# Whole-row maxima and one exponential per row of 2048 in a two-attention block

## The chip, the cores and the metric

The kernel runs on one core of one Trainium2 chip. The metric is device time in microseconds (us) of one execution. Engines: PE is TensorE, DVE is VectorE, ACT is ScalarE, POOL is GpSimd, SP issues DMAs.

## The reference

The input is `x` of shape (2, 2048, 256). Four layers follow one another, each on a layer norm of its input and added to it: attention a, a spiking feed-forward, attention b, the same feed-forward again. Cut to what matters here:

```
# attention a: 16 heads of 16; softmax over all 2048 keys, then only the row sums are used
att = softmax(einsum('blhd,bmhd->blmh', q, k) * scale, axis=2)
opt = einsum('blmh,blhd->blhd', att, v)
# attention b: 16 channels regrouped, softmax over 2048 positions, then a real product
attn = softmax(einsum('bhdt,bhds->bhts', k, v) * temperature, axis=-1)
out  = einsum('bhdt,bhts->bhds', q, attn)
# feed-forward: square(relu(x W_fc^T)) W_proj^T, then 5 steps of a spiking neuron, counted
```

Both softmaxes run over rows of 2048 scores.

## The kernel before

All work is cut into 32 tiles of 128 tokens (T), taken by every engine in the same order. In each tile there are 16 rows of scores per partition (one per head in attention a, one per row group in attention b), 2048 long. A row is two chunks of 1024 (CH), and a tile is 32 chunks (CPT), counted by `c`. The engines are written out by hand, one program for each, and meet through semaphores. Every other step of a tile (layer norms, projections, feed-forward, spikes) is hung on one of the chunks through tables such as `BESIDE`, `LATE` and `ALONE`: `relu=[20, 23]` means after chunks 20 and 23 of the program of that engine.

The first phase (`iterations`, `phase_a`) is attention a and the first feed-forward. For each chunk PE forms the scores in one of three PSUM buffers (`scores_a`, L851), DVE takes the negated maximum (L1097, `max_a`), and ACT takes the exponential in place in PSUM with the maximum as its bias and keeps the sum (L1349, `exp_a`). PE may refill the buffer when ACT is done. As the two chunks of a row have a maximum each, DVE then takes the smaller of the two negated maxima (L1105), POOL the distances, ACT their exponentials (L1361), POOL the corrected sums, and DVE the reciprocal (L1108). Tiles 3 to 10 also prepare slices of the second half of the sequence (`LATE`), tiles 11 to 30 do not (`ALONE`).

The second phase (`iterations_b`, `phase_b`) is attention b and the second feed-forward. Here the exponentials are needed: they are kept in SBUF (`expo`, in the buffer `big`, where the keys of the first phase were), and PE multiplies them by `q` (`product`, L772). Of the 32 chunks the 21 in `STAGED` are staged: DVE copies them, negated, from PSUM to SBUF in the same pass that takes the maximum (L1066, one pass and a short read-out of the result), and ACT works from SBUF. The other 11 go through a plain maximum (L1069) and ACT reads PSUM. A buffer comes free after DVE for a staged chunk and after ACT for another. The correction by the two chunk maxima runs in halves of 8 rows (`row_min` L1043, `half_distance`, `row_fac`, `half_sums`, `row_rec` L1050), and `weigh_q` multiplies it into `q`, once for each chunk.

The keys of the second batch are loaded by the SP queue during tiles 11 to 15 (`KEY_TILES`), all 16 heads into a part of `big` that the preparation has left.

Of the kernel before, what the change touches and what calls it, by code (L numbers as in the profile page):

```python
# [29 lines left out]
BF16 = mybir.dt.bfloat16  # L30
# [4 lines left out]
P = 128  # L35
# [15 lines left out]
HEAD_CUTS = [H * n // len(KEY_TILES) for n in range(len(KEY_TILES) + 1)]  # L51
# [19 lines left out]
LEFT = dict(turn_x2=9, kv=[11, 12, 14, 17], q=[19, 20], take_x2=7, take_k=15, take_v=16, take_q=[19, 20],  # L71
# [6 lines left out]
LATE = dict(turn_opt=7, out=[10, 10], turn_x2=12, kv=[13, 13, 14, 15], q=[20, 22],  # L78
            turn_x1=17, up=[18, 19, 19, 21, 23, 23, 23, 24], down=[26, 27, 27, 28, 29, 29, 30, 30],
            fac=0, take_opt=7, take_x2=10, take_x1=15, take_k=14, take_v=16,  # L80
            take_q=[22, 24], relu=[20, 23], take_y=29,
            rec=4, add=10, stats_x1=11, mean_x1=12, stats_x2=0, mean_x2=6)
SLICE_EARLY = dict(stats=[14, 14], mean=16, norm=[25, 25])
SLICE_LATE = dict(stats=[12, 16], mean=18, norm=[23, 24])
SLICE_V, SLICE_KQ, TAKE_SLICE_Q = [3, 5], [4, 6, 8, 9], 9
ALONE = dict(turn_opt=7, out=[8, 9], turn_x2=10, kv=[12, 13, 15, 15], q=[17, 19],
             turn_x1=18, up=[19, 21, 21, 21, 23, 23, 24, 24], down=[26, 26, 27, 28, 29, 30, 31, 31],
             fac=0, take_opt=5, take_x2=9, take_x1=17, take_k=14, take_v=14,
             take_q=[19, 30], relu=[20, 23], take_y=30,
             rec=3, add=9, stats_x1=14, mean_x1=15, stats_x2=1, mean_x2=5)  # L90


UP_B = [0, 0, 1, 1, 3, 5, 5, 5]

DOWN_B = [14, 16, 17, 17, 18, 18, 20, 21]
RELU_B, TAKE_Y_B, KEEP_B = [0, 5], 20, 16
STAGED = [1, 2, 3, 6, 8, 9, 10, 11, 12, 16, 17, 18, 19, 20, 21, 22, 23, 24, 25, 27, 28]


TURN_B, COLUMNS_B = 24, 27  # L100
# [3 lines left out]
PROD_AT = [6, 6, 9, 9, 12, 12, 15, 15], [22, 22, 25, 25, 28, 28, 31, 31]  # L104


CARRIED = [0, 0, 1, 1, 3, 3, 4, 4]
INF = float(np.finfo(np.float32).max)
# [31 lines left out]
def build(nc, x, w_in, b_in_col, b_in_row, w_out, b_out, wq, bq_col, wkv, bkv_row, temp, w_fc, w_proj, out):  # L140
# [9 lines left out]
    with ctx:  # L150
# [21 lines left out]
        px = [n.rearrange("p (s d) -> p s d", s=SUB) for n in early_x]  # L172
        early_T = carve(NE * KC * GROUP)
        pxT = early_T.rearrange("p (g k n) -> p g k n", g=NE, k=KC)
        pk = [carve(KC * GROUP).rearrange("p (m n) -> p m n", m=KC) for _ in range(2)]
        pres = carve(KC * GROUP).rearrange("p (m n) -> p m n", m=KC)
        pparts = [carve(PARTS * KC * GROUP // 2).bitcast(BF16).rearrange("p (a m n) -> p a m n", a=PARTS, m=KC) for _ in range(2)]
        w_in_sb = carve(KC * 3 * D).rearrange("p (k n) -> p k n", k=KC)
# [4 lines left out]
        s_stat = carve(SLS * 6).rearrange("p (s k) -> p s k", s=SLS)  # L183
        s_mv = carve(SLS * 2).rearrange("p (s k) -> p s k", s=SLS)
        s_var, s_rs = carve(SLS), carve(SLS)
# [51 lines left out]
        qw = sb("qw", [P, NCH, HALF, 2 * DH])  # L237
# [38 lines left out]
        att_step, ffn_step, qkv_step, w_step = (sem(n) for n in ("att_step", "ffn_step", "qkv_step", "w_step"))  # L276
# [7 lines left out]
        late_keys = sem("late_keys")  # L284
        s_loaded = [sem(f"s_loaded{r}") for r in range(2)]
# [22 lines left out]
        w_min, w_dlt, w_fac, w_sum, w_rec, w_qw = (sem(n) for n in ("w_min", "w_dlt", "w_fac", "w_sum", "w_rec", "w_qw"))  # L308
# [20 lines left out]
        def load_keys(eng, b, h0, h1, m0, m1, done, copies=range(8)):  # L329
            for n in copies:  # L330
                src = k_parts[K_SLOTS[n], h0 * DH:h1 * DH, b * SEQ + m0:b * SEQ + m1].rearrange("(h d) m -> d h m", d=DH)
                eng.dma_start(keys[n:P:8, b, h0:h1, m0:m1], src).then_inc(done, 16)
# [11 lines left out]
        def plan(it):  # L344

            if NE - 1 <= it < N_STEPS:
                return LATE
            return ALONE if N_STEPS <= it < T - 1 else BESIDE

# [62 lines left out]

        def row_chunk(c):

            return expo[:, c // NCH, (c % NCH) * CH:(c % NCH + 1) * CH]
# [3 lines left out]
        def _(sp):  # L419
# [80 lines left out]
            for n, (h0, h1) in enumerate(KEY_LOADS):  # L500
                load_keys(sp, 0, h0, h1, 0, SEQ, early_keys[n], range(4 if n == 0 else 0, 8))
# [31 lines left out]
            def phase_a(it, turn, _):  # L533
# [33 lines left out]
                if isinstance(it, int) and it in KEY_TILES:  # L567
                    n = it - KEY_TILES[0]
                    load_keys(sp, 1, HEAD_CUTS[n], HEAD_CUTS[n + 1], 0, SEQ, late_keys)
# [53 lines left out]
        def _(pe):  # L623
# [139 lines left out]
            def product(i, half, n):  # L763
# [7 lines left out]
                for sc in range(SC):  # L771
                    last = mm(bank_g[32 * sc:32 * sc + 32, :], qw[:, sc * BANK // CH, n, :],  # L772
# [4 lines left out]
            def head_scores(i, turn, c):  # L777
# [4 lines left out]
                if isinstance(i, int) and i == 0 and c < NBUF:  # L782
                    pe.wait_ge(exp_a, CPT * T + c - NBUF + 1)
                need(pe, max_b if (c - NBUF) % CPT in STAGED else exp_b, CPT * i + c - NBUF + 1)
                row = c // NCH * P
                for k in range(CH // BANK):
                    col = (c % NCH) * CH + k * BANK
                    last = mm(score_b(turn, c)[:, k * BANK:(k + 1) * BANK], bstack[:, 1 - par, 0, row:row + P],  # L788
# [42 lines left out]
            def phase_a(it, turn, b):  # L831
# [11 lines left out]
                for c in range(CPT):  # L843
                    if i is not None:
# [3 lines left out]
                        need(pe, exp_a, CPT * i + c - NBUF + 1)  # L848
                        for k in range(CH // BANK):
                            col = (c % NCH) * CH + k * BANK  # L850
                            last = mm(score_a(turn, c)[:, k * BANK:(k + 1) * BANK], qstack[:, par, c // NCH, :],  # L851
                                      keys[:, b, c // NCH, col:col + BANK], start=True, stop=True)
# [65 lines left out]
        def _(dve):  # L918
# [118 lines left out]
            def row_min(i, par, half):  # L1037
                t0 = HALF * half
                dve.wait_ge(max_b, CPT * i + CPT // 2 * (half + 1))
                need(dve, w_dlt, 2 * i + half)  # L1040
                if isinstance(i, int) and i == 0:
                    dve.wait_ge(att_dlt, T)
                v.tensor_tensor(nrow[:, 0:HALF], nmax[:, par, t0:t0 + HALF, 0], nmax[:, par, t0:t0 + HALF, 1], ALU.min) \  # L1043
                    .then_inc(w_min, 1)

            def row_rec(i, half):
                dve.wait_ge(w_sum, 2 * (2 * i + half) + 2)
                if isinstance(i, int) and i == 0:
                    dve.wait_ge(att_step, 2 * T)
                v.reciprocal(rec[:, 0:HALF], tot[:, 0:HALF]).then_inc(w_rec, 1)  # L1050

            def head_maxima(i, turn, c):
                par = turn % 2

                if c == 0:
                    need(dve, w_dlt, 2 * (i - 1))
                    if isinstance(i, int) and i == 0:
                        dve.wait_ge(att_dlt, T - 1)
                if i == 1 and c < CPT // 2:
                    if c % NCH == 0:  # L1060
                        dve.wait_ge(prod_done, c // NCH + 1)
                elif c % (CPT // 4) == 0:
# [646 lines left out]
```

## Time and profile before

| | |
|---|---|
| Median of 3 runs | 2628.71 us (2628.62 to 2633.24) |
| Profiled execution, span from first to last instruction | 2626.1 us |
| Profiled execution, its own time | not listed apart from the runs; the median lies 2.6 us above the span |
| Busy: PE, DVE, ACT, POOL | 2311.8, 2484.6, 2524.0, 1289.4 us |
| Mean granted TensorE clock | 0.983 |

Busy is the time in which an engine ran at least one instruction. Instructions of DVE and ACT overlap a little at their ends, so the time that one takes from its engine is read from start to start, and its duration is longer than that. Idle time of an engine counts only where the next step waits for that engine.

### The profile page before, as it was taken

What the parts mean: (1) busy time and instruction counts of PE and PEld (TensorE: products, weight loads), DVE (VectorE), ACT (ScalarE), POOL (GpSimd) and SP (SyncE); (2) the same over time, 40 slices, a digit from 0 to 9 for tenths busy, and PEclk for the clock granted to TensorE, in tenths of its full rate; (3) what the DMA queues carried; (4) which work ended last, traced back from release to release, by engine and by line L of the source; (5) the groups of instructions that cost most, each with busy time, mean ns of one, the idle gap of its engine ahead of it and who ended that gap; (6) DMA issues with size and microseconds to landing.
All of it is one profiled execution on the core that took longest, in us unless ns stands there. A gap on an engine that the chain in (4) does not pass through costs nothing. (4 is left out here: it accounts for less than half of the span.)

```text
span 2626.1 us, 39744 instructions
## 1 busy us (share of the span) xinstructions
PE 2311.8 (88%) x12672; PEld 1068.3 (41%) x12672; DVE 2484.6 (95%) x3268; ACT 2524.0 (96%) x4763; POOL 1289.4 (49%) x1902
## 2 busy tenths in 40 slices
PE   5788888888877888888878999999999999999998
PEld 2245555433433443443442343434434344443434
DVE  5799999999999999999998999999999999999995
ACT  4899999999999999999999999999999999999994
POOL 0146676655554554554554244344444434444544
PEclk8899999999999999999999999999999999999999
DMA  6612213133311111111111111111111111111110
GB/s 211 138 44 65 78 50 85 53 94 81 70 41 45 30 38 45 31 37 45 31 55 48 46 46 43 34 49 45 33 45 46 42 35 49 45 34 44 46 30 17
DMA packets 190935, 140.82 MB, mean 54 GB/s; under 512 B 92163, under 2 KB 177669, under 8 KB 190726
## 3 DMA queue, kind: packets, MB, share of 16 engines
q1 hardware_dynamic: 190406, 137.69, 19.1%
q8 instruction: 100, 1.64, 0.3%
q14 instruction: 109, 0.89, 0.1%
q10 hardware_dynamic: 320, 0.59, 0.1%
HBM read 92.04 MB, written 41.94 MB: 51 GB/s over the span
## 5 line engine op out<-in xcount | busy, mean ns | idle before, releaser
L1097 DVE TENSOR_REDUCE nmax<-score 128x1 f32<-128x1024 f32 x1024 | 1198.7, 1213 | 62.4 <-PE score L851 50.8
L1349 ACT ACTIVATE score<-score,nmax 128x1024 f32<-128x1024 f32 x1024 | 1128.4, 1116 | 30.5 <-DVE nmax L1097 28.0
L851 PE MATMUL score<-big,shared 128*128 128x512 bf16 x2048 | 637.2, 396 | 228.5 <-ACT score L1349 192.2
L1066 DVE TENSOR_SCALAR_CACHE_REDUCE big<-score 128x1024 f32<-128x1024 f32 x672 | 787.4, 1214 | 5.9 <-PE score L788 3.0
L1303 ACT ACTIVATE big<-big,nmax 128x1024 f32<-128x1024 f32 x672 | 765.9, 1144 | 3.4 <-DVE big L1066 1.8
L788 PE MATMUL score<-shared 128*128 128x512 bf16 x2048 | 558.8, 382 | 39.6 <-ACT big L1303 34.8
L772 PE MATMUL bank_g<-big,qw 128*32 128x512 f32 x4096 | 492.1, 598 | 0.2 <-POOL qw L1519 0.2
L1069 DVE TENSOR_REDUCE nmax<-score 128x1 f32<-128x1024 f32 x352 | 414.7, 1215 | 19.0 <-PE score L788 17.3
L1303 ACT ACTIVATE big<-score,nmax 128x1024 f32<-128x1024 f32 x352 | 389.2, 1111 | 4.5 <-DVE nmax L1069 4.5
L851 PEld LDWEIGHTS score<-big,shared 128*128 128x128 bf16 x2048 | 134.4, 98 | 550.3 <-ACT score L1349 476.8
L788 PEld LDWEIGHTS score<-shared 128*128 128x128 bf16 x2048 | 162.5, 98 | 415.3 <-ACT big L1303 168.1
L747 PEld LDWEIGHTS bank_f<-norms,w_fc_sb 128*128 128x128 f32 x2048 | 264.0, 191 | 62.4 <-ACT hid L1266 27.0
L747 PE MATMUL bank_f<-norms,w_fc_sb 128*128 128x128 f32 x2048 | 281.8, 279 | 6.8 <-ACT hid L1266 3.1
L758 PE MATMUL bank_f<-w_proj_sb,hid 128*128 128x256 f32 x1024 | 283.2, 383 | 3.3 <-ACT hid L1266 3.2
L1475 POOL TENSOR_SCALAR spk<-y 128x256 f32<-128x256 f32 x248 | 266.4, 1074 | 24.9 <-POOL cnt L1477 15.2
L1349 ACT ACTIVATION_READ_ACCUMULATOR score<-score,nmax 128x1 f32 x1024 | 236.9, 231 | 0.0
L758 PEld LDWEIGHTS bank_f<-w_proj_sb,hid 128*128 128x128 f32 x1024 | 191.6, 190 | 72.2 <-ACT hid L1266 16.2
L772 PEld LDWEIGHTS bank_g<-big,qw 128*32 128x32 f32 x4096 | 107.0, 109 | 260.8 <-issue 247.1
L1447 POOL TENSOR_SCALAR var<-mv 128x1 f32<-128x1 f32 x96 | 22.8, 238 | 385.3 <-DVE mv L1012 342.2
L1477 POOL TENSOR_TENSOR cnt<-cnt,spk 128x256 f32<-128x256 f32 x248 | 180.3, 727 | 28.5
L1459 POOL TENSOR_TENSOR hid<-hid 128x512 f32<-128x512 f32 x122 | 127.0, 1041 | 60.6 <-ACT hid L1266 60.6
L1303 ACT ACTIVATION_READ_ACCUMULATOR big<-big,nmax 128x1 f32 x672 | 129.6, 193 | 0.0
(150 smaller groups left out, 1870.6 us busy)
## 6 DMA issues: line engine op xcount, KB each, us to landing
shared<-q_parts SPq DMA_DIRECT2D x256, 64.0 KB, 2.4
shared<-kb_parts SPq DMA_DIRECT2D x256, 64.0 KB, 2.2
shared<-vb_parts SPq DMA_DIRECT2D x256, 64.0 KB, 2.2
big<-k_parts SPq DMA_DIRECT2D x48, 192.0 KB, 5.2
big<-k_parts SPq DMA_DIRECT2D x24, 256.0 KB, 8.1
kb_parts<-pieces SPq DMA_DIRECT2D x96, 64.0 KB, 1.6
vb_parts<-pieces SPq DMA_DIRECT2D x96, 64.0 KB, 1.6
shared<-in_x SPq DMA_DIRECT2D x32, 128.0 KB, 2.4
```

The costliest lines, as they stand in the source:

```text
L747: last = mm(bank_f[:, (f % 4) * P:(f % 4 + 1) * P], w_fc_sb[:, k, f * P:(f + 1) * P], xnT[:, k, :], start=(k == 0), stop=(k == KC - 1))
L758: last = mm(bank_f[:, 0:D], hid[:, f * P:(f + 1) * P], w_proj_sb[:, f, :], start=(f == 0), stop=(f == FF // P - 1))
L772: last = mm(bank_g[32 * sc:32 * sc + 32, :], qw[:, sc * BANK // CH, n, :], expo[:, HALF * half + n, sc * BANK:(sc + 1) * BANK], start=(hal ...
L788: last = mm(score_b(turn, c)[:, k * BANK:(k + 1) * BANK], bstack[:, 1 - par, 0, row:row + P], bstack[:, 1 - par, 1, col:col + BANK], start ...
L851: last = mm(score_a(turn, c)[:, k * BANK:(k + 1) * BANK], qstack[:, par, c // NCH, :], keys[:, b, c // NCH, col:col + BANK], start=True, s ...
L1066: v.tensor_scalar(row_chunk(c), score_b(turn, c)[:, :], -1.0, INF, ALU.mult, ALU.min, accum_out=nmax[:, par, c // NCH, c % NCH:c % NCH + 1 ...
L1069: v.tensor_reduce(nmax[:, par, c // NCH, c % NCH:c % NCH + 1], score_b(turn, c)[:, :], AX.X, ALU.max, negate=True).then_inc(max_b, 1)
L1097: v.tensor_reduce(nmax[:, par, c // NCH, c % NCH:c % NCH + 1], score_a(turn, c)[:, :], AX.X, ALU.max, negate=True).then_inc(max_a, 1)
L1303: a.activation(row_chunk(c), row_chunk(c) if staged else score_b(turn, c)[:, :], ACT.Exp, bias=nmax[:, par, c // NCH, c % NCH:c % NCH + 1] ...
L1349: a.activation(s[:, :], s[:, :], ACT.Exp, bias=nmax[:, par, c // NCH, c % NCH:c % NCH + 1], accum_out=esum[:, par, c // NCH, c % NCH:c % N ...
L1475: ins = g_.tensor_scalar(spk[:, :], y_n, LEVELS[k // 2], 0.0, ALU.is_gt, ALU.add)
L1477: ins = g_.tensor_tensor(cnt[:, :], cnt[:, :], spk[:, :], ALU.add)
```

## The change

From tile 3 on (`WIDE`), and in the whole second phase, every chunk is staged: DVE writes it negated to SBUF in the pass that takes its maximum. The second chunk's pass starts from the first one's result in place of a constant, so the second result is that of the whole row, and it waits for the first. ACT then takes one exponential of 2048 in place in SBUF, with one bias and one sum. A PSUM buffer comes free after DVE alone. In the first phase the staged rows lie in a ring of four (`STAGES`) in `big`; to make room, the keys of heads 8 to 15 of the second batch go where the first batch's heads 0 to 7 were, and are loaded once tile 15 is past them (`MOVED`). The corrections between two chunk maxima fall away, and `weigh_q` is one multiplication per half. `wide_slots` puts the two chunks of a row directly behind each other. The tables that hang the other steps on chunks are shifted by a few places (`LATE_WIDE`, `ALONE_WIDE`, `END_WIDE`, `UP_B`, `PROD_AT` and the like). The core of the diff:

```diff
+WIDE = 3
+STAGES = 4
+KEPT = H // 2
+HEAD_CUTS = [KEPT * n // len(KEY_TILES) for n in range(len(KEY_TILES) + 1)]
+MOVED = [(8, 12), (12, 16)]
...
+def wide_slots():
+    return [(t, half) for t in range(H) for half in range(NCH)]
+WIDE_SLOTS = wide_slots()
+SLOT_OF = {at: n for n, at in enumerate(WIDE_SLOTS)}
...
+                if it == TPB - 1:
+                    sp.wait_ge(scores_a, CPT * it + SLOT_OF[KEPT - 1, 1] + 1)
+                    for (h0, h1), done in zip(MOVED, moved_keys):
+                        load_keys(sp, 1, h0, h1, done)
...
-                need(pe, max_b if (c - NBUF) % CPT in STAGED else exp_b, CPT * i + c - NBUF + 1)
+                need(pe, max_b, CPT * i + c - NBUF + 1)
...
-                        need(pe, exp_a, CPT * i + c - NBUF + 1)
+                        held = CPT * i + c - NBUF
+                        need(pe, exp_a if held < CPT * WIDE else max_a, held + 1)
...
+            def row_rec(i, par, half):
+                n, t0 = 2 * i + half, HALF * half
+                dve.wait_ge(exp_b, H * i + HALF * (half + 1))
+                need(dve, w_qw, n)
...
+                v.reciprocal(rec[:, 0:HALF], esum[:, par, t0:t0 + HALF, 0]).then_inc(w_rec, 1)
+            def stage_chunk(dst, src, top, start, done):
+                v.tensor_scalar(dst, src, -1.0, start, ALU.mult, ALU.min, accum_out=top).then_inc(done, 1)
...
-                if c in STAGED:
-                    v.tensor_scalar(row_chunk(c), score_b(turn, c)[:, :], -1.0, INF, ALU.mult, ALU.min,
-                                    accum_out=nmax[:, par, c // NCH, c % NCH:c % NCH + 1]).then_inc(max_b, 1)
-                else:
-                    v.tensor_reduce(nmax[:, par, c // NCH, c % NCH:c % NCH + 1], score_b(turn, c)[:, :],
-                                    AX.X, ALU.max, negate=True).then_inc(max_b, 1)
+                if half == 1:
+                    dve.wait_ge(max_b, CPT * i + SLOT_OF[t, 0] + 1)
+                stage_chunk(expo[:, t, half * CH:(half + 1) * CH], score_b(turn, c)[:, :], nmax[:, par, t, half:half + 1],
+                            nmax[:, par, t, 0:1] if half else INF, max_b)
...
+            def tile_maxima(i, turn, c):
...
+                row = H * (i - WIDE) + t
+                if half == 0 and row >= STAGES:
+                    dve.wait_ge(exp_a, CPT * WIDE + row - STAGES + 1)
+                if half == 1:
+                    dve.wait_ge(max_a, CPT * i + SLOT_OF[t, 0] + 1)
+                stage_chunk(stage_of(i, t)[:, half * CH:(half + 1) * CH], score_a(turn, c)[:, :], nmax[:, par, t, half:half + 1],
+                            nmax[:, par, t, 0:1] if half else INF, max_a)
...
+            def row_exp(row, par, t, done):
+                a.activation(row, row, ACT.Exp, bias=nmax[:, par, t, 1:2], scale=-1.0,
+                             accum_out=esum[:, par, t, 0:1]).then_inc(done, 1)
...
-                for c in range(NCH):
-                    last = g_.tensor_tensor(qw[:, c, :, 0:DH].rearrange("p (r m) j -> p r m j", m=KC),
...
+                g_.tensor_tensor(qw[:, half, :, 0:DH].rearrange("p (r m) j -> p r m j", m=KC), q[:, 4 * half:4 * half + 4, :, :],
+                                 rec[:, 0:HALF].rearrange("p (r m) -> p r m", m=KC).unsqueeze(3).broadcast_to([P, 4, KC, DH]),
+                                 ALU.mult).then_inc(w_qw, 1)
```

## Rows read from the trace of the kernel before

**Rows 1.** The page's totals: busy us, share of the span, instructions.

```profile
PE 2311.8 (88%) x12672; PEld 1068.3 (41%) x12672; DVE 2484.6 (95%) x3268; ACT 2524.0 (96%) x4763; POOL 1289.4 (49%) x1902
```

**Rows 2.** Windows between tile starts: us, busy of each engine, clock, DMA share, GB/s.

```profile
195.50:524.30 328.80, 286.81 (x1364) 166.73 (x1364) 318.74 (x356) 328.80 (x650) 223.62 (x278) 1.00 0.24 67
524.30:1308.70 784.40, 639.40 (x2820) 308.53 (x2820) 765.01 (x781) 778.82 (x1501) 415.54 (x580) 0.97 0.19 49
1308.70:1491.40 182.70, 156.11 (x902) 65.33 (x902) 171.15 (x250) 175.38 (x331) 80.23 (x129) 0.99 0.19 56
1491.40:2565.10 1073.70, 1047.38 (x6778) 434.51 (x6776) 1056.19 (x1653) 1072.20 (x1991) 492.61 (x809) 1.00 0.14 41
```

**Rows 3.** Waits from 524.3 to 1308.7 us: total us, times, longest.

```profile
PEld score L851 <- ACT score L1349: 336.6, 453, 1.5
...
DVE nmax L1097 <- PE score L851: 12.8, 27, 0.5
```

**Rows 4.** Timeline of ACT, second phase: start us, us, engine, line, operation.

```profile
2032.36 1.14 ACT L1303 ACTIVATE big<-big,nmax 128x1024 f32<-128x1024 f32 x1
2033.40 0.19 ACT L1303 ACTIVATION_READ_ACCUMULATOR big<-big,nmax 128x1 f32 x1
...
2035.76 0.37 ACT L1271 ACTIVATE y<-bank_f 128x256 f32<-128x256 f32 x1
...
2048.70 1.11 ACT L1303 ACTIVATE big<-score,nmax 128x1024 f32<-128x1024 f32 x1
2049.71 0.19 ACT L1303 ACTIVATION_READ_ACCUMULATOR big<-score,nmax 128x1 f32 x1
2049.81 0.59 ACT L1266 ACTIVATE hid<-bank_f 128x512 f32<-128x512 f32 x1
```

**Rows 5.** Timeline of DVE, first phase, a tile after 759 us.

```profile
760.47 0.42 DVE L1082 BATCH_NORM_STATS2 st<-xout 128x6 f32<-128x256 f32 x1
760.80 2.34 DVE L1097 TENSOR_REDUCE nmax<-score 128x1 f32<-128x1024 f32 x2
763.06 0.24 DVE L1108 RECIPROCAL rec<-tot 128x16 f32<-128x16 f32 x1
...
770.01 0.41 DVE L1116 TENSOR_TENSOR xin<-bank_f,shared 128x256 f32<-128x256 f32 x1
770.34 5.73 DVE L1097 TENSOR_REDUCE nmax<-score 128x1 f32<-128x1024 f32 x5
...
777.46 0.17 DVE L1012 BATCH_NORM_AGGREGATE mv<-st 128x2 f32<-128x6 f32 x1
```

**Rows 6.** Staging passes: a stretch of the critical chain, and the read-out's group.

```profile
2019.01 5.80 DVE big L1066 x10
...
L1066 DVE DVE_READ_ACCUMULATOR big<-score 128x1 f32 x672 | 55.6, 83 | 0.0
```

**Rows 7.** Timeline of DVE: operations that wait for the one ahead.

```profile
2005.35 3.45 DVE L1069 TENSOR_REDUCE nmax<-score 128x1 f32<-128x1024 f32 x3
2008.84 0.17 DVE L1043 TENSOR_TENSOR nrow<-nmax 128x8 f32<-128x8 f32 x1
2009.03 1.22 DVE L1069 TENSOR_REDUCE nmax<-score 128x1 f32<-128x1024 f32 x1
...
2617.96 1.80 DVE L1029 SCALAR_TENSOR_TENSOR cnt<-y,cnt 128x256 f32<-128x256 f32 x4
```

**Rows 8.** Groups of instructions by line: busy us, mean ns, idle before.

```profile
L938 DVE TENSOR_SCALAR shared<-big 128x256 f32<-128x256 f32 x16 | 5.5, 408 | 6.3 <-POOL big L1417 6.3
...
L1026 DVE TENSOR_SCALAR cnt<-y 128x256 f32<-128x256 f32 x2 | 0.6, 290 | 1.0 <-ACT y L1271 1.0
...
L1324 ACT ACTIVATE xin<-bank_g,temp_sb 128x256 f32<-128x256 f32 x30 | 14.0, 466 | 0.0
...
L1326 ACT ACTIVATE xin<-bank_g 128x256 f32<-128x256 f32 x30 | 11.7, 389 | 0.0
```

**Rows 9.** DMA issues: KB each, median us to landing.

```profile
big<-k_parts SPq DMA_DIRECT2D x24, 256.0 KB, 8.1
```

More of the change, by code:

```diff
@@ L77 @@
               rec=4, add=11, stats_x1=12, mean_x1=13, stats_x2=6, mean_x2=7)
[L78 to L82, printed above, removed]
+LATE_WIDE = dict(turn_opt=8, out=[11, 11], turn_x2=13, kv=[14, 14, 15, 16], q=[20, 22],
+                 turn_x1=18, up=[20, 20, 21, 21, 24, 24, 24, 25], down=[27, 28, 28, 29, 29, 30, 30, 31],
+                 fac=0, take_opt=6, take_x2=10, take_x1=16, take_k=14, take_v=14,
+                 take_q=[20, 24], relu=[18, 22], take_y=28,
+                 rec=4, add=11, stats_x1=12, mean_x1=13, stats_x2=0, mean_x2=6)
@@ new lines @@
+ALONE_WIDE = dict(turn_opt=8, out=[10, 10], turn_x2=11, kv=[13, 13, 15, 15], q=[18, 20],
+                  turn_x1=19, up=[20, 21, 22, 22, 24, 24, 25, 25], down=[27, 28, 28, 29, 29, 30, 31, 31],
+                  fac=0, take_opt=4, take_x2=8, take_x1=16, take_k=12, take_v=14,
+                  take_q=[18, 28], relu=[18, 22], take_y=28,
+                  rec=4, add=10, stats_x1=14, mean_x1=15, stats_x2=1, mean_x2=5)
+END_WIDE = dict(turn_opt=9, out=[11, 12], turn_x2=13, kv=[14, 15, 16, 17], q=[19, 21],
+                turn_x1=19, up=[20, 21, 22, 22, 24, 24, 25, 26], down=[27, 27, 28, 28, 29, 30, 31, 31],
+                fac=0, take_opt=6, take_x2=10, take_x1=16, take_k=14, take_v=14,
+                take_q=[20, 20], relu=[18, 22], take_y=28,
+                rec=4, add=12, stats_x1=13, mean_x1=14, stats_x2=6, mean_x2=7)
@@ L284, in build @@
         late_keys = sem("late_keys")
+        moved_keys = [sem(f"moved_keys{n}") for n in range(len(MOVED))]
         s_loaded = [sem(f"s_loaded{r}") for r in range(2)]
@@ L500, in _ @@
             for n, (h0, h1) in enumerate(KEY_LOADS):
-                load_keys(sp, 0, h0, h1, 0, SEQ, early_keys[n], range(4 if n == 0 else 0, 8))
+                load_keys(sp, 0, h0, h1, early_keys[n], range(4 if n == 0 else 0, 8))
                 if n == 0:
@@ L771, in product @@
                 for sc in range(SC):
-                    last = mm(bank_g[32 * sc:32 * sc + 32, :], qw[:, sc * BANK // CH, n, :],
+                    last = mm(bank_g[32 * sc:32 * sc + 32, :], qw[:, half, n, :],
                               expo[:, HALF * half + n, sc * BANK:(sc + 1) * BANK],
@@ L1046, in row_rec @@
[L1046 to L1050, printed above, removed]
+            def row_rec(i, par, half):
+                n, t0 = 2 * i + half, HALF * half
+                dve.wait_ge(exp_b, H * i + HALF * (half + 1))
+                need(dve, w_qw, n)
+                if n == 0:
+                    dve.wait_ge(att_step, sums_before(T))
+                v.reciprocal(rec[:, 0:HALF], esum[:, par, t0:t0 + HALF, 0]).then_inc(w_rec, 1)
@@ L1071, in head_maxima @@
-                if c == 15:
-                    row_min(i, par, 0)
-                if c == (25 if i == 0 else 18):
-                    row_rec(i, 0)
-                if c == 31:
-                    row_min(i, par, 1)
+                    if i < 2:
+                        dve.wait_ge(exp_a, exps_before(T - 1 + i))
+                    else:
+                        dve.wait_ge(exp_b, H * (i - 1))
+                if i == 0 and (t, half) == (H - STAGES, 0):
+                    dve.wait_ge(exp_a, exps_before(T))
@@ new lines, in head_maxima @@
+                if c == (26 if i == 0 else 20):
+                    row_rec(i, par, 0)
+            def tile_maxima(i, turn, c):
+                par = turn % 2
+                if c == 0:
+                    need(dve, att_dlt, min(i - 1, WIDE))
+                    if i - 2 >= WIDE:
+                        dve.wait_ge(exp_a, exps_before(i - 1))
+                dve.wait_ge(scores_a, CPT * i + c + 1)
+                t, half = slot_at(i, c)
+                if i < WIDE:
+                    v.tensor_reduce(nmax[:, par, t, half:half + 1], score_a(turn, c)[:, :],
+                                    AX.X, ALU.max, negate=True).then_inc(max_a, 1)
+                    return
+                row = H * (i - WIDE) + t
[5 more added lines that the diff above has]
+                            nmax[:, par, t, 0:1] if half else INF, max_a)
@@ L1101, in phase_a @@
                     if i1 is not None:
[L1102 removed]
+                        if c == 0 and i1 < WIDE:
                             dve.wait_ge(max_a, CPT * i1 + CPT)
```

235 lines of the change are left out of this document (103 added, 132 removed).

## The prediction

> **What bounds the kernel now.** I read the totals first, then the span cut at the starts of tiles, then who waits for whom in those cuts, and last single instructions.
>
> The totals show two engines almost equally full, ACT at 96% and DVE at 95%, with PE at 88% [rows 1]. A whole-span share cannot say which of the two paces a tile, so the span is cut. The minimum over both chunks of a row on L1105 runs once at the start of every tile of the first phase, the one on L1043 once per half tile of the second; their starts give the cuts. Tiles 3 to 10 take 328.8 us for 8, so 41.10 each; tiles 11 to 30 take 784.4 for 20, so 39.22; 28 tiles of the second phase take 1073.7, so 38.35 [rows 2]. In the first of these stretches ACT is busy all the time, in the last it lacks 1.5 of 1073.7 us, and in the middle 5.6 of 784.4. DVE lacks 10, 19 and 17.5 us. So ACT paces all three, and DVE follows with 0.6 to 1.3 us free per tile. The waits agree: PE waits for ACT's exponential before it refills a PSUM buffer (336.6 us of weight loads held back in the middle stretch), while DVE waits for PE only 27 times there, about once a tile, 12.8 us in all [rows 3]. What the change does is thus read from two prices: what it takes off ACT, and what it puts on DVE, which has under 1.3 us to give.
>
> **ACT, a row of 2048.** What an instruction takes from its engine is the distance to the next start. In the second phase an exponential of 1024 from SBUF takes 1.04 us to the start of its read-out (2032.36, 2033.40); from PSUM it takes 1.01, and the read-out 0.10 more (2048.70, 2049.71, 2049.81) [rows 4]: about 1.14 and 1.11 us. The trace has no row of 2048. A copy of 256 lasts 0.37 and a relu of 512 lasts 0.59 [rows 4], so 256 elements cost 0.22 us and 1024 more cost 0.88. One exponential of 2048 is then 1.04 + 0.88 + 0.10 = 2.02 us, against 2.22 for two from PSUM and 2.25 for a mixed pair. A tile of 16 rows saves some 3.2 us on ACT in the first phase and 3.7 in the second, and the second phase also loses two small exponentials of correction factors. ACT falls to about 36 of 39 us in the first phase and 34.5 in the second. That is a real saving, but only the part that DVE allows can reach the span.
>
> **DVE, the two passes.** Before, a chunk of 1024 is a plain maximum or a staging pass (multiply by -1, store in SBUF, keep the minimum). Five maxima in a row take 5.73 us [rows 5], and one alone lasts 1.22 [rows 7], so 1.13 each. Five staging passes with their read-outs take 5.80, of which 0.08 is the last read-out: 1.144 each, because the next pass starts together with the read-out of the one before [rows 6]. After, every chunk from tile 3 on is staged: 0.013 more for each of 32 chunks of a first-phase tile, 0.4 us.
>
> The larger price is new. The second pass of a row takes the first one's minimum as its starting value, a [128,1] operand, and waits for the semaphore that the first pass's read-out raises. It stands directly behind that pass, so nothing else fills the wait. The trace has this dependency in two places. At L1043 the operation waits for the maximum just ahead of it: three maxima end at 2008.80 and it starts at 2008.84, where an unwaited neighbour starts about 0.08 before the end [rows 7]. The four operations on L1029, each waiting for the one before, take 1.80 us [rows 7], 0.45 each, where an unwaited one of the same 256 elements takes 0.33 [rows 5]: again 0.12 more. In the new pair the read-out starts 1.144 after its pass and takes 83 ns [rows 6], and the second pass follows the 35 ns or so of [rows 7] later: 118 ns a row. The scores of the second pass are waited for too, but they are there earlier.
>
> For that wait the Trainium skill has a rule that speaks the other way: "VectorE: DVE Perf Modes", section "The DRAIN you can't avoid", reports that eight copies take equally long with a semaphore after each as with one after the last, so a semaphore costs nothing extra. The gaps of [rows 7] stand against it here; by the rule the 118 ns would be 0 and the sum would be that of the third case below.
>
> The starting value itself has no row: no staging pass before takes its start from memory. From below it is free. From above, the normalisation on L938, with two [128,1] operands and 256 elements, takes 408 ns; the comparison of the same size on L1026 with constants takes 290 [rows 8]. If both run at the same rate, an operand costs 59 ns. ACT points the same way: the copy on L1324 with a [128,1] scale takes 466 ns, the one on L1326 without it 389 [rows 8]. Against it: 408 is also what a statistics pass of 256 elements takes (0.41 to 0.42 in [rows 5]), so L938 may simply run at half the rate with free operands. I take 58 ns, because the operand shows on ACT as well, and keep 0 for the range.
>
> A row on DVE is then 1.144 + 0.118 + 1.144 = 2.406 us with a free operand and 2.464 with a priced one, where two maxima took 2.26. Sixteen rows: 38.50 or 39.42.
>
> **What else moves.** On DVE the small operation over the maxima goes (0.08 to 0.2 us a time); six others remain. An operation takes its duration less the 0.08 by which the next overlaps it (760.47, 0.42 long, next at 760.80): two statistics passes of 0.33, a reciprocal of 0.16, an addition of 0.33, two aggregates of 0.09 [rows 5], 1.33 together. Tiles 3 to 10 also have a slice's statistics and normalisation: two each of 0.33 and 0.09, as in [rows 5], and of 0.32, as L938 in [rows 8], 1.48 together. A second-phase tile keeps two reciprocals, one statistics pass and one aggregate, 0.74. POOL loses corrections and half of the weighing of q; it is busy 415.5 of 784.4 us [rows 2], so that is worth nothing on the path. PE loses its wait for ACT and is released by DVE alone; its work is unchanged, and it was busy 639 of 784 and 1047 of 1074 us. Its score buffers come free about an exponential earlier, which mends the once-a-tile wait of DVE; I count DVE without such waits. If that cover fails it is 0.5 us a tile. The ring of four staging rows makes DVE wait for an exponential four rows back, begun some 7 us earlier with 2 us of work: covered as long as ACT has 3 us a tile to spare. The SP queue now holds back 16 key loads of 256 KB until half of tile 15 is scored; such a load lands in 8.1 us [rows 9]. They must be there when head 8 of tile 16 comes up, a whole tile of 40 us later. Behind them on SP stand the stores of tile 12, which wait for results of the second half of that tile anyway. I count nothing; if the loads came late, PE would stand once, for less than 20 us.
>
> **The sum.** With the priced operand: tiles 11 to 30, 39.42 + 1.33 = 40.75 against 39.22, +1.53 x 20 = 31; tiles 3 to 10, 42.23 against 41.10, +1.13 x 8 = 9; second phase 40.16 against 38.35, +1.81 x 28 = 51. Between the phases (182.7 us, DVE busy 171.2) most of the growth of some 4.6 tiles falls into idle time: +3. At the end the last half tile grows by 0.9 and the last exponential by 0.85, and a chain through POOL goes: +1. Together +95 us: 2626.1 becomes 2721. Only the span of the profiled execution is given; the median of the runs lies 2.6 us above it, which I add: 2724. With a free operand the three terms are 12, 2 and 25, and the whole is 2626 + 42 + 3 = 2671.
>
> **The cases.**
> 1. DVE becomes the bound, wait and operand both priced: 2724, between 2705 and 2745. For it: [rows 7] and [rows 8]. Chance 0.50.
> 2. DVE becomes the bound, operand free: 2671, 2655 to 2690. For it: 408 ns fits a half-rate pass. Chance 0.30.
> 3. The other side, faster: the second pass is not held by the wait, and ACT's saving arrives. Without 118 ns for each of 976 rows (61 tiles of 16) case 1 loses 115 us: 2609. With a free operand too it is 2556, where a second-phase tile of DVE would be 37.3, still above ACT and PE. This decides at one number: all that a row pays on DVE above two bare staging passes. If that is under about 74 ns (72 us over 976 rows), the kernel is faster. Against it is the gap in [rows 7]. The rule of the Trainium skill named above would lead here. Chance 0.06.
> 4. Slower still: DVE waits for scores or for the staging ring besides, 0.5 to 1 us a tile as it does now once a tile [rows 3]: 2750 to 2785. Against it: PE and ACT both have spare time. Chance 0.10.
> The rest, 0.04, is near no change: a measurement of this kernel can tell about 0.2%.
>
> The range from 2660 to 2748 holds cases 1 and 2 nearly whole. Chances: faster by over 0.2% 0.06, within 0.2% 0.03, slower 0.91.
>
> **What would show it.** In the new profile DVE should be at 97% or more and ACT near 86%, PE waiting for DVE and no longer for ACT. Between the two passes of a row the second should start 1.26 us after the first, and the next row's first pass 1.14 (free operand) or 1.20 us (priced) after that. The exponential should be near 2.0 us. A tile should take 42.2, 40.7 and 40.2 us in the three stretches. The prediction is wrong if the second pass starts with the read-out of the first, if ACT stays full, or if DVE shows idle time ahead of its passes.

## The result and the profile after

The changed kernel takes 2796.56 us (median of 4 runs, 2791.67 to 2798.25); the kernel before, on the same chip, 2628.66. The ratio is 1.0636, 95% interval [1.0623, 1.0649]: slower, as forecast, but by 168 us where 95 were forecast, and outside the range. The profiled execution has a span of 2794.7 us.

The page's totals after, which answer to [rows 1]:

```profile
PE 2388.0 (85%) x12672; PEld 1091.8 (39%) x12672; DVE 2598.0 (93%) x4455; ACT 2332.3 (83%) x2718; POOL 1182.1 (42%) x1466
```

ACT fell by 192 us, so its work was saved. DVE rose by 113 us, and yet its share fell from 95% to 93%: the span grew by 55 us more than DVE's busy time. DVE is the bound and stands still somewhere.

The windows between tile starts, cut as in [rows 2] (8 tiles, 20 tiles, the passage, 28 tiles), now at every 32nd staging pass; columns as there:

```profile
194.10:545.20 351.10, 288.95 (x1368) 173.55 (x1366) 333.41 (x605) 306.00 (x387) 218.81 (x251) 0.97 0.23 64
545.20:1378.90 833.70, 655.27 (x2820) 321.95 (x2820) 801.33 (x1401) 714.37 (x839) 397.87 (x500) 0.91 0.18 46
1378.90:1551.20 172.30, 146.62 (x772) 56.43 (x772) 160.69 (x282) 142.70 (x163) 67.28 (x87) 0.93 0.18 50
1551.20:2709.70 1158.50, 1092.11 (x6776) 437.27 (x6776) 1108.65 (x1905) 984.41 (x1036) 413.04 (x521) 1.00 0.15 39
```

A tile takes 43.89, 41.69 and 41.38 us, against 41.10, 39.22 and 38.35 before. ACT needs 38.3, 35.7 and 35.2 us of that. DVE (the third busy column) lacks 17.7, 32.4 and 49.9 us, which is 1.6 to 2.2 us a tile, in the stretches in which it sets the pace. PE waits for DVE where [rows 3] had it wait for ACT; the waits of the second stretch (total us, times, longest):

```profile
PEld score L905 <- DVE big L1101: 364.5, 399, 1.6
```

Where DVE stands is told by its groups by line over the whole span (busy us, mean ns, idle before and what ended it):

```profile
L1101 DVE TENSOR_SCALAR_CACHE_REDUCE big<-score,nmax 128x1024 f32<-128x1024 f32 x976 | 1252.0, 1283 | 103.1 <-DVE big L1101 3.8 <-PE score L836 3.1 <-PE score L905 0.4
L1101 DVE TENSOR_SCALAR_CACHE_REDUCE big<-score 128x1024 f32<-128x1024 f32 x976 | 1187.0, 1216 | 10.1 <-PE score L905 7.6 <-PE score L836 2.4
```

They are the second pass of a row, with nmax among its inputs, and the first. Ahead of the second lie 103.1 us of idle time, ahead of the first 10.1. Of the 103.1 only 3.5 are put down to another engine, and with 10.0 ahead of the first passes PE holds the passes up for 13.5 us in the whole span. So the lower granted TensorE clock of the second stretch (0.91, against 0.97 in [rows 2]) does not explain the loss. One row, in the timeline of DVE (start us, us):

```profile
2102.01 1.22 DVE L1101 TENSOR_SCALAR_CACHE_REDUCE big<-score 128x1024 f32<-128x1024 f32 x1
2103.15 0.08 DVE L1101 DVE_READ_ACCUMULATOR big<-score 128x1 f32 x1
2103.36 1.28 DVE L1101 TENSOR_SCALAR_CACHE_REDUCE big<-score,nmax 128x1024 f32<-128x1024 f32 x1
2104.57 0.08 DVE L1101 DVE_READ_ACCUMULATOR big<-score,nmax 128x1 f32 x1
2104.57 1.22 DVE L1101 TENSOR_SCALAR_CACHE_REDUCE big<-score 128x1024 f32<-128x1024 f32 x1
```

The first pass takes 1.14 to its read-out, as in [rows 6]; the second pass takes 1.21 to its own, 65 ns more with its operand in memory. But the second pass begins 0.204 us after the first one's read-out (2103.152 and 2103.356 in the trace's full figures): 83 ns of read-out and 121 of nothing, where the forecast had 83 and 35.

What fills the 121 ns shows in the chain that ended last (start us, us, what), at the same place of a later row; DVEq is DVE's sequencer:

```profile
2747.30 2.45 DVE big L1101 x4
2749.75 0.03 issue
2749.78 0.02 DVEq L1120
2749.80 0.06 issue
2749.86 0.10 DVE big L1101
```

Between the read-out's end and the second pass stands an instruction of the sequencer alone, 21 ns long, with gaps of 0.03 and 0.06 us around it. L1120 is the wait on the row's own first pass in the second phase, L1142 the same wait in the first phase. Their instructions (count, then shortest, median and longest in ns, first and last start) occur 512 and 464 times, once for each of the 976 rows:

```profile
L1120 DVEq EVENT_SEMAPHORE  x512: 21/21/21, 1421.7 to 2749.8; - x171
L1142 DVEq EVENT_SEMAPHORE  x464: 21/21/21, 195.3 to 1419.2; - x155
```

The program writes two waits ahead of a second pass, first the scores, then the first pass. The pass carries the one written first; the other has become an instruction of its own, and it is the one that ends last. In [rows 7] the operation on L1043 carried its wait itself, hence 35 ns.

### The profile page after: what moved, and what is told of

It is laid out like the page before. It is cut to its first block and busy times, and to the rows that moved or that the text cites. A ratio compares the mean times of both kernels' runs of the same rounds, so it can differ in the third digit from the quotient of the medians.

```text
span 2794.7 us, 39693 instructions
## 1 busy us (share of the span) xinstructions
PE 2388.0 (85%) x12672; PEld 1091.8 (39%) x12672; DVE 2598.0 (93%) x4455; ACT 2332.3 (83%) x2718; POOL 1182.1 (42%) x1466
## 5 line engine op out<-in xcount | busy, mean ns | idle before, releaser
L1356 ACT ACTIVATE big<-big,nmax 128x2048 f32<-128x2048 f32 x976 | 1949.5, 2000 | 186.5 <-DVE big L1101 181.2
L1101 DVE TENSOR_SCALAR_CACHE_REDUCE big<-score,nmax 128x1024 f32<-128x1024 f32 x976 | 1252.0, 1283 | 103.1 <-DVE big L1101 3.8
L1101 DVE TENSOR_SCALAR_CACHE_REDUCE big<-score 128x1024 f32<-128x1024 f32 x976 | 1187.0, 1216 | 10.1 <-PE score L905 7.6
L905 PE MATMUL score<-big,shared 128*128 128x512 bf16 x2048 | 670.7, 415 | 273.2 <-DVE big L1101 218.0
L836 PE MATMUL score<-shared 128*128 128x512 bf16 x2048 | 579.6, 385 | 84.4 <-DVE big L1101 74.3
L1569 POOL TENSOR_TENSOR qw<-qcol,rec 128x128 f32<-128x128 f32 x64 | 30.2, 471 | 539.3 <-DVE rec L1097 517.3
L1356 ACT ACTIVATION_READ_ACCUMULATOR big<-big,nmax 128x1 f32 x976 | 186.1, 191 | 0.0
L1333 ACT ACTIVATE hid<-bank_f 128x512 f32<-128x512 f32 x128 | 75.7, 592 | 100.8 <-PE bank_f L795 53.6
L1135 DVE TENSOR_REDUCE nmax<-score 128x1 f32<-128x1024 f32 x96 | 112.1, 1215 | 30.1 <-PE score L905 29.2
L1378 ACT ACTIVATE score<-score,nmax 128x1024 f32<-128x1024 f32 x96 | 104.6, 1091 | 27.7 <-DVE nmax L1135 26.7
```

Source lines behind the costliest of these rows:

```text
L1101: v.tensor_scalar(dst, src, -1.0, start, ALU.mult, ALU.min, accum_out=top).then_inc(done, 1)
L1135: v.tensor_reduce(nmax[:, par, t, half:half + 1], score_a(turn, c)[:, :], AX.X, ALU.max, negate=True).then_inc(max_a, 1)
L1356: a.activation(row, row, ACT.Exp, bias=nmax[:, par, t, 1:2], scale=-1.0, accum_out=esum[:, par, t, 0:1]).then_inc(done, 1)
L1378: a.activation(s[:, :], s[:, :], ACT.Exp, bias=nmax[:, par, c // NCH, c % NCH:c % NCH + 1], accum_out=esum[:, par, c // NCH, c % NCH:c % N ...
```

## The experiments

**Theory A**: the 86 ns beyond the forecast are the price of a wait that is an instruction of its own. **Rival B**: an operand that was just written is fetched only once the wait is over. **Rival C**: a read-out's signal simply arrives later than a plain operation's. **Rival case 4** of the prediction: VectorE would be held by scores or by the ring anyway. (VectorE is DVE in the rows, ScalarE ACT, TensorE PE, GpSimd POOL. The medians of the kernel before beside the runs that follow are 2624.3 to 2629.4 us; each ratio is to its own.)

**The two waits in the other order.** In both helpers of the passes:

```diff
-                dve.wait_ge(scores_b, CPT * i + c + 1)
                 if half == 1:
                     dve.wait_ge(max_b, CPT * i + SLOT_OF[t, 0] + 1)
+                dve.wait_ge(scores_b, CPT * i + c + 1)
```

> The edit: ahead of a second pass its two waits change places in the program (own first pass, then scores, instead of scores, then own first pass); nothing else. Theory A (the trace after shows a semaphore instruction of 21 ns of its own between the read-out's end and the second pass; the wait written last became that instruction, and the gap of 121 ns instead of 35 ns is its price): the wait on the own first pass now rides on the second pass itself, read-out's start to second pass falls from 204 to about 118 ns, a row from 2.558 to 2.472 us, 86 ns x 976 rows = 84 us less where nothing hides it: 2712 to 2730. Rival B (an operand that the first pass has just written is fetched only once the wait is over) and rival C (the signal of a read-out simply arrives later than a plain operation's): the gap stays near 121 ns and the time at 2790 to 2800.

Measured: 2714.53 us, ratio to before 1.0333 [1.0318, 1.0349]; 82 us less than after. Its timeline of DVE:

```profile
2104.89 0.08 DVE L1101 DVE_READ_ACCUMULATOR big<-score 128x1 f32 x1
2105.00 1.28 DVE L1101 TENSOR_SCALAR_CACHE_REDUCE big<-score,nmax 128x1024 f32<-128x1024 f32 x1
2106.21 0.08 DVE L1101 DVE_READ_ACCUMULATOR big<-score,nmax 128x1 f32 x1
2106.21 1.22 DVE L1101 TENSOR_SCALAR_CACHE_REDUCE big<-score 128x1024 f32<-128x1024 f32 x1
```

Read-out to second pass is 117 ns (2104.885, 2105.002), a gap of 35 behind the read-out, as in [rows 7]. The sequencer's instruction is still there, now for the scores, but it runs while the pass ahead is still busy (here at 2104.446, 0.44 us ahead of the read-out). B and C fall: operand and read-out are the same as before the edit. Moving one line is worth 3%. The idle time ahead of the second passes falls from 103.1 to 32.4 us:

```profile
L1101 DVE TENSOR_SCALAR_CACHE_REDUCE big<-score,nmax 128x1024 f32<-128x1024 f32 x976 | 1250.8, 1282 | 32.4 <-PE score L836 2.5 <-PE score L905 0.7
```

That is 70.7 of the 79.3 us by which the profiled spans differ (2794.7 and 2715.4); the rest was not followed. That 86 ns on all 976 rows come so close to the measured 82 us is in part luck: in 186 of the rows, counted in the trace, a small operation stands between the two passes and fills part of the gap. The three stretches:

```profile
194.80:537.50 342.70, 282.77 (x1342) 173.37 (x1366) 334.12 (x605) 305.05 (x387) 218.30 (x251) 0.98 0.24 65
537.50:1347.00 809.50, 638.98 (x2765) 321.24 (x2820) 799.65 (x1403) 711.60 (x840) 398.39 (x501) 0.91 0.18 47
1514.40:2633.50 1119.10, 1065.33 (x6664) 437.40 (x6776) 1105.00 (x1907) 979.18 (x1036) 413.10 (x521) 1.00 0.15 41
```

That is 42.84, 40.47 and 39.97 us a tile, where the prediction had 42.23, 40.75 and 40.16.

**Constant start, waits kept.**

```diff
-                            nmax[:, par, t, 0:1] if half else INF, max_b)
+                            INF, max_b)
```

> The second pass starts from a constant instead of the first pass's result; both waits stay as they are. It leaves out the maximum over the whole row (only the second half's is found) and the exponential is flattened with a small scale so that it stays finite. Theory A: the gap ahead of the second pass stays at about 121 ns, and only the 65 ns by which the second pass is longer than the first (1.209 against 1.144) go: 65 ns x 976 = 63 us, 2733. Rival B (the fetch of the operand makes the gap): the gap falls to about 35 ns too, a row is 2.41 us, 147 us less, about 2650. If the starting operand in memory costs nothing and the second pass is longer for another reason: unchanged, 2796.

Measured: 2732.34 us, 1.0399 [1.0382, 1.0417]; 64 us less than after. Theory A's 2733, against B's 2650. In its timeline the second pass (2104.23) has lost its operand and is as short as the first, and still begins 0.20 after the read-out:

```profile
2104.02 0.08 DVE L1104 DVE_READ_ACCUMULATOR big<-score 128x1 f32 x1
2104.23 1.22 DVE L1104 TENSOR_SCALAR_CACHE_REDUCE big<-score 128x1024 f32<-128x1024 f32 x1
2105.38 0.08 DVE L1104 DVE_READ_ACCUMULATOR big<-score 128x1 f32 x1
```

So the operand costs 65 ns a pass by itself, and has no part in the gap.

**An operand in memory, no wait on the own first pass.** The start is a [128,1] column written once at the beginning; the lines with max_a and max_b ahead of the passes go.

> The second pass starts from a number that was written to memory once, at the kernel's beginning, so it needs no wait on its own first pass, and has none; it still has an operand in memory. The same part is left out as in the run with the constant start (the whole row's maximum; flattened exponential). Theory A: second pass follows the first at its own pitch, row 1.144 + 1.209 = 2.353 us, 0.205 less than after, on 976 rows 200 us less: 2597, unless ScalarE (36 us a tile) or TensorE takes over before that, so 2595 to 2625. Theory that the wait is not what the time hangs on (TensorE's scores or the ring of banks are late as well, my case 4): the time stays over 2700 with TensorE's waits turned from VectorE to its own work.

Measured: 2629.47 us, 1.0011 [1.0002, 1.0020]; 85 us under the reordered run, 167 under after. The second pass now starts with the first one's read-out (2102.61), and its pitch, from its start to that of the next pass, is 1.205:

```profile
2102.61 0.08 DVE L1104 DVE_READ_ACCUMULATOR big<-score 128x1 f32 x1
2102.61 1.28 DVE L1104 TENSOR_SCALAR_CACHE_REDUCE big<-score,far 128x1024 f32<-128x1024 f32 x1
2103.82 0.08 DVE L1104 DVE_READ_ACCUMULATOR big<-score,far 128x1 f32 x1
```

It came out 4 us above the upper end expected, and far from the 2700 of case 4, which falls. Most of the wait lies on the path: 205 ns for 976 rows are 200 us, of which 167 arrive. In 186 rows a small operation stands between the two passes and hides part of it, and in the second phase VectorE now waits for TensorE's scores (8.7 us from 1600 to 2500 us).

**The full computation with rows in pairs.**

```diff
-    return [(t, half) for t in range(H) for half in range(NCH)]
+    return [(t + n, half) for t in range(0, H, 2) for half in range(NCH) for n in range(2)]
```

> The whole computation, with one list changed: the passes go over rows in pairs (row 0 first half, row 1 first half, row 0 second half, row 1 second half), so that the result that a second pass waits for is a whole pass old (1.1 us) when it is asked for. Waits and starting operand stay. Theory A (and any theory by which the 204 ns are the distance between two dependent neighbours): the wait is over before it is asked for, row 2.35 to 2.40 us (2.35 if the wait's own instruction is hidden, up to 0.04 more if not), tiles 39.0 alone, 40.5 with a slice, 38.3 in the second phase: 2610 to 2640, at or slightly under the kernel before (2628.7). Rival D (the exponentials come in twos every 4.7 us then, and four stage rows are too few for that, or TensorE runs out of free banks): VectorE waits for exponentials, over 2680.

Measured: 2633.06 us, 1.0022 [1.0013, 1.0032]. The result that a second pass waits for is a whole pass old, and the second pass starts with the read-out ahead of it; both waits are still in the program. 163 us of the 168 come back through the order of the rows alone. Rival D falls. The stretches, with 40.64, 38.85 and 38.79 us a tile (the last is 0.5 over the expected 38.3):

```profile
197.70:522.80 325.10, 276.87 (x1342) 169.07 (x1366) 321.48 (x605) 302.86 (x386) 216.43 (x250) 1.00 0.25 68
522.80:1299.70 776.90, 615.11 (x2765) 323.57 (x2820) 776.62 (x1403) 715.17 (x841) 398.51 (x502) 0.93 0.19 49
1464.30:2550.50 1086.20, 1044.89 (x6665) 444.50 (x6776) 1074.81 (x1904) 965.98 (x1037) 413.24 (x521) 1.00 0.15 42
```

**Neither price** (constant start and no wait).

> Neither price: the second pass starts from a constant and has no wait on its own first pass (left out, as in the two runs before: the whole row's maximum, and a flattened exponential). Theory A, with VectorE still the bound: the 61 ns by which a pass with an operand in memory is longer in the run without the wait (pitch 1.205 against 1.144) go from 976 rows, 60 us under that run's 2629.5: 2570. Rival E (another engine is next in line: TensorE shows 99% busy slices in the second phase, ScalarE 88%): it gains less than half of that, 2600 or more, and VectorE falls under 96% with its idle time ended by TensorE's scores or by exponentials.

Measured: 2602.09 us, 0.9907 [0.9889, 0.9925], 27 us under the run with operand and without wait, not 60: rival E. The two long stretches say where:

```profile
518.10:1275.30 757.20, 602.95 (x2765) 323.64 (x2820) 756.98 (x1401) 707.02 (x841) 398.20 (x502) 0.95 0.19 51
1436.60:2514.90 1078.30, 1037.68 (x6665) 446.15 (x6777) 1047.66 (x1904) 973.35 (x1037) 413.27 (x521) 1.00 0.14 42
```

In the first phase a tile takes 37.86 us and DVE is still full. In the second it takes 38.51, DVE lacks 30.6 us, and PE is next: from 1600 to 2500 us its scores held DVE up 71 times, 25.8 us, against 46 times, 8.7 us in the run with the operand. So, with these slots, the cheaper pass wins 0.3 us a tile in the second phase (38.84 to 38.51) and 0.9 in the first (38.79 to 37.86).

**Both single edits** (waits reordered, constant start).

> Both single edits together: the two waits in the other order, and the constant start (left out, as before: the whole row's maximum, and a flattened exponential). If the two prices simply add up, the row is 1.144 + 0.118 + 1.144 = 2.406 us and the time 2796.6 - 82 - 64 = 2650 (82 and 64 being what each edit alone took off); that is also case 2 of the prediction, the free operand, priced there at 2671. If one hides the other (the operand is fetched while the wait's signal travels): over 2670.

Measured: 2661.32 us, 1.0125 [1.0108, 1.0142]. 135 us less than after, where the two edits alone sum to 146. The two stretches are 39.50 and 39.22 us a tile; sixteen rows of 2.406 are 38.5, and with the small operations' 0.74 the second phase should take 39.24:

```profile
523.00:1312.90 789.90, 631.29 (x2820) 325.08 (x2820) 780.57 (x1401) 709.57 (x841) 399.04 (x501) 0.93 0.18 48
1478.30:2576.40 1098.10, 1068.47 (x6778) 444.31 (x6776) 1082.99 (x1904) 978.08 (x1036) 413.17 (x521) 1.00 0.14 41
```

On the row the two prices add up. The 11 us are not clear of noise: taken from the ratios, each to its own kernel before, the shortfall is 8 us, and the intervals of the four ratios leave that much open.

**Pairs, with the products' slots moved.**

```diff
-PROD_AT = [8, 8, 10, 10, 13, 13, 15, 15], [24, 24, 27, 27, 29, 29, 31, 31]
+PROD_AT = [8, 8, 10, 10, 12, 12, 14, 14], [23, 23, 25, 25, 27, 27, 29, 29]
```

> The run in pairs, and the slots of the products moved: 8, 8, 10, 10, 12, 12, 14, 14 and 23, 23, 25, 25, 27, 27, 29, 29 instead of 13, 13, 15, 15 and 24 to 31 at their ends. In the run in pairs VectorE stands still about 0.2 us twice in a tile of the second phase, ahead of slots 0 and 16, where TensorE still has the products of slots 13 and 15 (29 and 31) to do. Theory F: those 0.4 us a tile are TensorE's lateness at these two slots, and a slot or two without products ahead of them takes it away: 0.4 x 30 tiles = 12 us, 2621, just under the kernel before. Rival: the work comes late elsewhere, for the products are only moved: 2633 as in the run in pairs.

Measured: 2677.62 us, 1.0196 [1.0176, 1.0216], 45 us worse than the run in pairs. Neither expectation came: theory F falls, and the moved work cost more than the nothing that the rival gave it. A tile of the second phase takes 40.19 us, and DVE's waits for scores grow from 8.9 to 33.9 us (1600 to 2500 us). PE's timeline shows the squeeze:

```profile
2020.85 1.92 PE L820 MATMUL bank_g<-big,qw 128*32 128x512 f32 x16
2022.71 1.04 PE L836 MATMUL score<-shared 128*128 128x512 bf16 x4
2023.67 1.92 PE L820 MATMUL bank_g<-big,qw 128*32 128x512 f32 x16
```

Two products and the scores of two slots take PE 2.82 us, VectorE needs 2.35 for two slots; so by this reading each of the four pairs in a row costs PE 0.5 us of its lead. The second list also starts one slot earlier, where PE waits for the weighed q 0.4 us a tile; which of the two weighs more was not told apart.

**Neither price, full computation: GpSimd takes the smaller of a row's two results.**

```diff
+                            g_.tensor_scalar(low[:, par, t:t + 1], nmax[:, par, t, 0:1], nmax[:, par, t, 1:2], 0.0,
+                                             ALU.min, ALU.add).then_inc(least_a, 1)
...
-                a.activation(row, row, ACT.Exp, bias=nmax[:, par, t, 1:2], scale=-1.0,
+                a.activation(row, row, ACT.Exp, bias=top, scale=-1.0,
```

> The whole computation with neither price, in 49 of the 61 wide tiles (11 to 30 of the first phase, 3 to 31 of the second): both passes of a row start from the constant and need no wait on each other; GpSimd takes the smaller of a row's two results (16 small operations of one column a tile, about 0.24 us each by its other one-column operations) and ScalarE's exponential waits for that. In pairs, with the moved products. If VectorE's passes are the bound: 61 ns x 16 rows x 49 tiles = 48 us less than the run in pairs with moved products, 2573 to 2590, 1.5 to 2% under the kernel before. Rival G: GpSimd, which has operations of 1 us in between, hands the maxima over too late, and the exponentials, with four stage rows alone in the first phase, hold VectorE up: 2620 or more, with VectorE waiting for exponentials.

Measured: 2730.04 us, 1.0397 [1.0380, 1.0413]. Rival G's time came, and part of the loss is the moved products that the run was built on. Its wait did not: VectorE's waits between 1600 and 2500 us are put down to TensorE's scores (60.6 us), not to exponentials. Both sides of the handover show waits: between 1600 and 2500 us GpSimd stood waiting for VectorE's passes ahead of these small operations, and ScalarE waited for them:

```profile
ACT big L1360 <- POOL low L1589: 140.5, 112, 1.7
POOL low L1589 <- DVE big L1104: 125.3, 95, 2.2
```

**The same for half the rows of 20 tiles, products where they were.**

> The whole computation: the run in pairs (products where they were), and in tiles 11 to 30 of the first phase GpSimd takes the smaller of the two results for rows 0 to 7 alone, ahead of its long operations of the second half of the tile, so that in these rows VectorE has neither price. 8 rows x 61 ns x 20 tiles = 10 us under the run in pairs where nothing hinders it: 2621 to 2624, 0.2% under the kernel before. Rival: GpSimd's maxima come too late for the four stage rows here too, as in the run with all rows: 2633 or more.

Measured: 2660.79 us, 1.0118 [1.0103, 1.0133], 28 us worse than the run in pairs; most tiles of that stretch take 40.5 instead of 38.8 us. GpSimd's waits, 678 to 1299 us:

```profile
POOL low L1592 <- DVE big L1110: 162.6, 46, 4.3
```

The rival's time came, but not by its wait: DVE's waits in that window are put down to PE's scores (20.6 us, where the run in pairs shows none), none to exponentials. A likely path, read from the waits and not tested: GpSimd stands ahead of the new operations until a pass is done, up to 4.3 us at a time; its normalisations and squares behind come late to PE, and PE's scores then to DVE. The 10 us of saved operand are lost.

**The change in the first phase alone**, in pairs, with the second phase of the kernel before.

> The whole computation: the change in the first phase alone (tiles 3 to 31 as in the run in pairs), the second phase as in the kernel before (chunks with maxima of their own, and its slots). In the run in pairs a tile with a slice takes 40.86 us and a tile alone 38.82, against 41.10 and 39.22 before, and a tile of the second phase 38.78 against 38.35: the first phase wins 8 x 0.24 + 20 x 0.40 = 10 us and the second loses 0.43 x 30 = 13, which is why the two came out level. With the second phase of before the gain is kept and the loss is not: 2626.8 - 10 = 2617, 0.3 to 0.5% under the kernel before. Rival: the passage between the phases (tiles 30 to 33, which take 39.4, 39.9, 43.6 and 41.7 in the run in pairs) gets longer where a row-wise tile meets a chunk-wise one, by more than the 10 us: 2627 or more.

Measured: 2619.95 us (5 runs, 2617.75 to 2622.28), ratio 0.9964 [0.9951, 0.9978]: 0.36% faster than the kernel before. The first phase's stretches, 40.79 and 38.84 us a tile where [rows 2] has 41.10 and 39.22:

```profile
197.00:523.30 326.30, 280.56 (x1369) 169.62 (x1367) 321.79 (x603) 303.00 (x386) 216.86 (x250) 0.99 0.25 68
523.30:1300.00 776.70, 621.56 (x2820) 322.57 (x2820) 776.50 (x1401) 715.49 (x841) 399.59 (x502) 0.94 0.19 49
```

The two stretches gain 2.5 and 7.7 us, the 10 expected. The profiled spans differ by 5.6 (2620.5 and 2626.1), as this execution reached tile 3 1.5 us later (197.0 against 195.5) and tiles 31 to 34 take 1.5 us more (166.2 against 164.6); the medians differ by 9.

## Why the prediction was wrong

- **Direction and bound: right.** ACT's saving is real and does not arrive, because DVE becomes the bound through what the second pass pays. In the runs that change only the price of a row the time follows DVE's row, until PE takes over in the second phase.
- **ACT: right in size.** The exponential of 2048 is 2.00 us from start to start (1.91 to its read-out and 0.09), forecast 2.02; ACT needs 35.7 and 35.2 us a tile, forecast 36 and 34.5. It can be read in the timeline:

```profile
2102.13 2.00 ACT L1356 ACTIVATE big<-big,nmax 128x2048 f32<-128x2048 f32 x1
2104.04 0.19 ACT L1356 ACTIVATION_READ_ACCUMULATOR big<-big,nmax 128x1 f32 x1
2104.68 2.00 ACT L1356 ACTIVATE big<-big,nmax 128x2048 f32<-128x2048 f32 x1 [0.46 <-DVE big L1101]
```

- **The starting value in memory: right.** Taken as 58 ns, measured 65 beside the wait and 61 without it. Case 2, the free operand, is ruled out. There is luck in the number: it assumed that the pass on L938 and the one on L1026 run at the same rate, which no run tests, and it was carried from 256 elements to 1024.
- **The wait: the step that failed.** Of "the second pass follows the 35 ns or so of [rows 7] later: 118 ns a row" the measured value is 204. The sentence behind it, "the scores of the second pass are waited for too, but they are there earlier", took a second wait to be free because it is satisfied. It is not free where it is written first: the pass carries it, the other wait becomes an instruction of its own, and here that was the one that ends last. L1043, the model, was a case in which the wait on the operation ahead was written first. 86 ns x 976 rows = 84 us, and the order of the waits gave 82. With the waits reordered the term has its forecast size, the row is 1.145 + 0.118 + 1.209 = 2.472 against the forecast 2.464, and the time 2714.5 lies inside case 1's 2705 to 2745. On the other side the sum charged the wait in full to every row, though in 186 of the 976 a small operation runs in it.
- **The range** had no bound for it: its upper end took the wait as known, since a row of the trace showed one. DVE's busy share (97% forecast, 93% found) and idle time ahead of its passes were named as what would show the prediction wrong, and they did.
- **Case 3's floor** of 2556 read PE wrongly: a DVE tile of 37.3 us would not be above PE, which was busy 1047.4 us for 28 tiles in [rows 2], 37.4 each. The run with neither price stopped at 2602, where PE's scores hold DVE up.
- **The once-a-tile wait of DVE** was rightly left out: 3.5 us are put down to PE ahead of all second passes, 10.0 ahead of all first ones. Case 4 did not come.
- **Tiles with a slice** take 42.84 with the waits reordered against 42.23 forecast, 5 us over eight tiles; not followed.
- **The rule of the Trainium skill** ("VectorE: DVE Perf Modes", section "The DRAIN you can't avoid": a semaphore after each operation costs nothing extra) holds here where the result is old when it is asked for: in the run in pairs a second pass has the pitch of the run without that wait, 1.205 us. It does not hold where the next operation waits for the one directly ahead, 118 or 204 ns. The measurement decides. On the instruction that cost the difference the Trainium skill has a sentence too: "Perfetto Trace Analysis", section "Identifying Dependency Chains", says that an instruction with waits on several engines may get semaphore instructions put ahead of it. The trace agrees, with the row of 21 ns on L1120.

## What to carry to other kernels

Before a wait is priced, count the waits in front of that instruction: here only the one written first rode on it, so the one that ends last belongs first. Better still, put a step of other work between a result and the operation that needs it: interleaving two rows took away 163 us with a change to one list. And where the engine that takes over the load has 1 us a tile to spare, every tenth of a microsecond that a row adds to it has to be priced, since 976 rows make 98 us of it.

## What the runs showed of the hardware that was not expected

- The place of one line, two waits written the other way round, is worth 82 us of 2796 (3%): 121 ns against 35 from a read-out's end to the pass that needs it.
- A wait that is satisfied early costs nothing measurable on VectorE here: its sequencer's instruction runs while the pass ahead is busy, and in the run in pairs a second pass has the same 1.205 us as in the run without that wait.
- A [128,1] starting value in memory makes a pass of 1024 elements 61 to 65 ns longer, 5 to 6%, whether it was just written or long before.
- With VectorE cheaper, the second phase stops at 38.51 us a tile, where the scores of TensorE, busy 1037.7 of 1078.3 us, hold it up; the kernel before stood at 38.35 there with other slots. No run here found anything to win in that phase; other slots were tried once, and cost time.
